# A new order of operations on GpSimd, TensorE and ScalarE in a windowed top-k attention block

**Trace summary.** One profiled execution on the slowest core, in us unless ns is written; L12 is line 12 of the kernel. 1 busy time (PEld: TensorE's weight loads), 2 busy tenths in 40 slices (PEclk: granted clock), 3 DMA queues, 4 the chain that ended last, 5 costly groups with the idle time before them and its releaser, 6 DMA issues.

```text
span 484.2 us, 19276 instructions
## 1 busy us (share of the span) xinstructions
PE 344.9 (71%) x6074; PEld 235.3 (49%) x6074; DVE 372.7 (77%) x3213; ACT 295.9 (61%) x969; POOL 269.8 (56%) x437
## 2 busy tenths in 40 slices
PE   3948677688767686766877776867686777768664
PEld 2524445465545454444654444545555544445553
DVE  5979978786988769797858879687969688796920
ACT  2656357665765566676657565666757575656853
POOL 2336465645645667566455567675656555676532
PEclk9967668975987779799778698797969786987955
DMA  8110101010010202010100202020101002020000
GB/s 269 31 69 3 68 4 48 35 41 33 19 60 5 73 5 73 5 46 33 41 33 5 73 5 73 5 73 5 50 23 46 33 5 73 5 73 7 7 7 12
DMA packets 20947, 19.07 MB, mean 39 GB/s; under 512 B 1984, under 2 KB 20544, under 8 KB 20928
## 3 DMA queue, kind: packets, MB, share of 16 engines
q1 hardware_dynamic: 20352, 17.31, 10.6%
q10 hardware_dynamic: 576, 1.52, 0.9%
HBM read 3.62 MB, written 2.10 MB: 12 GB/s over the span
## 4 chain that ended last, share of the span: by engine, by line
PE 39%; issue 27%; POOL 18%; ACT 9%; DVE 3%; DMA 2%; POOLq 2%; SPq 0%; ACTq 0%
POOL A L371 6%; PE bank L951 6%; PE bank L957 6%; PE bank L996 5%; PE bank L988 3%; POOL W L391 3%; PE bank L1027 3%; PE bank L952 2%; PE bank L1009 2%; PE bank L1050 2%; POOL Y L379 2%; DMA X<-x 2%; PE bank L1028 2%; PE bank L1017 2%; PE bank L972 2%
## 5 line engine op out<-in xcount | busy, mean ns | idle before, releaser
L838 DVE MATCH_REPLACE8 R<-top,R 128x67 f32<-128x67 f32 x768 | 154.7, 214 | 0.0
L574 ACT ACTIVATE WT<-bank 128x512 f32<-128x512 f32 x64 | 38.2, 597 | 137.3 <-PE bank L996 137.3
L835 DVE MAX8 top<-R 128x8 f32<-128x67 f32 x768 | 117.2, 216 | 0.0
L835 DVE MAX8 first<-S 128x8 f32<-128x67 f32 x256 | 39.7, 218 | 83.0 <-POOL W L391 75.3
L397 POOL TENSOR_TENSOR ND<-DEN,RD 128x128 f32<-128x128 f32 x32 | 14.6, 458 | 140.8 <-ACT DEN L586 140.8
L951 PE MATMUL bank<-KN,CO 128*32 128x268 f32 x512 | 54.5, 506 | 28.7 <-POOL A L371 20.1
L371 POOL TENSOR_TENSOR A<-Q,HM 128x512 f32 (+1 forms) x64 | 68.6, 1073 | 10.6 <-PE bank L957 6.9
L838 DVE MATCH_VALUE_LOAD R<-top,R 128x8 f32 x768 | 61.3, 80 | 0.0
L957 PE MATMUL bank<-KQ,A 128*32 128x67 f32 x2048 | 55.4, 266 | 0.0
L996 PE MATMUL bank<-CO,W 128*128 128x128 f32 x256 | 50.3, 330 | 6.1 <-POOL W L391 6.1
L1035 PE MATMUL bank<-X,CO 128*128 (+1 forms) x64 | 16.3, 339 | 49.8 <-ACT OUT L649 49.8
(11 more groups left out here) (127 smaller groups left out, 749.2 us busy)
## 6 DMA issues: line engine op xcount, KB each, us to landing
KQ<-Q SPq DMA_DIRECT2D x32, 160.0 KB, 2.1
KN<-QM SPq DMA_DIRECT2D x32, 160.0 KB, 2.1
HV<-HT SPq DMA_DIRECT2D x16, 160.0 KB, 2.1
X<-x SPq DMA_DIRECT2D x8, 256.0 KB, 7.7
out<-OUT SPq DMA_DIRECT2D x32, 64.0 KB, 1.5
CO<-consts ACTq DMA_DIRECT2D x1, 537.5 KB, 6.8
WE<-weights ACTq DMA_DIRECT2D x1, 449.0 KB, 4.4
WE<-weights ACTq DMA_DIRECT2D x1, 433.5 KB, 7.6
```

Of the source, the lines that this page charges most:

```text
L574: a.activation(WT[:, :, u].rearrange("p k g h t -> p k (g h t)"), pW[u], ACT.Copy, scale=1.0 / TAKEN).then_inc(wt_copied, 1)
L835: v.max(found[:, k], src[:, u, k]).then_inc(top8_found, 1)
L838: v.match_replace(R[:, u, k], found[:, k], src[:, u, k], TAKEN).then_inc(marked, 1)
```

**Starting point.**

- time, median of 3 runs: 488.34 us (486.49 to 497.57)
- profiled execution: its time, its span: 486.06 us, 484.2 us
- TensorE matmul busy: 344.9 us, 71%
- VectorE busy: 372.7 us, 77%
- ScalarE busy: 295.9 us, 61%
- GpSimd busy: 269.8 us, 56%
- mean granted TensorE clock: 0.804
- chain that ended last: PE 39%, issue 27%, POOL 18%, ACT 9%, DVE 3%

**Computes.**

```python
# x: 2 x 2048 x 128; 8 heads of 16; window 64, the 32 nearest keys are kept
h = layernorm(x) * (1 + ca) + sa
q, v = relu(h @ enc_q), relu(h @ enc_v)              # per head
dist = sqrt((metric * (k_window - q) ** 2).sum() + 1e-8)
topd, loc = the 32 smallest of the 64 distances
infl = exp(-topd); infl = infl / (infl.sum() + 1e-8)
context = infl @ v[loc]
context += (|q| > 0.2) * 0.1 * (q / |q|) @ (hebb_U @ hebb_V)
x = x + ga * (q * context) @ decoder
h = layernorm(x) * (1 + cb) + sb                     # LN2
x = x + gb * (real(ifft(fft(h) @ w)) + bias)
```

**Modification.** The order of calls in three engines' bodies changes; no operation is added or taken away.

```diff
--- before.py
+++ after.py
@@ -432,19 +432,19 @@
 
             def body(i, e):
                 weigh(2 * i - 1, 1 - e, 1)
+                expand(i + 1, 1 - e, 0)
                 distance(2 * i, 0)
                 expand(i + 1, 1 - e, 1)
                 if isinstance(i, int) and i == 0:
                     for w in range(AHEAD, B * UNITS):
                         squares(w)
+                if e == 1:
+                    hebbian(i - 1)
+                weigh(2 * i, e, 0)
+                distance(2 * i + 1, 1)
                 refined(i - 1)
-                weigh(2 * i, e, 0)
                 scaled(i - 1)
-                distance(2 * i + 1, 1)
                 gated(i - 1, 1 - e)
-                if e == 0:
-                    hebbian(i)
-                expand(i + 2, e, 0)
 
             for w in range(AHEAD):
                 squares(w)
@@ -452,7 +452,6 @@
             pool.wait_ge(cleared, 3)
             expand(0, 0, 0)
             expand(0, 0, 1)
-            expand(1, 1, 0)
             run(pool, body)
 
         @block.scalar
@@ -656,33 +655,33 @@
 
             def body(i, e):
                 scores(2 * i + 1, 1)
+                residual(i - 2)
                 centre(i - 2)
                 spread(i - 2)
+                ln_spread(i - 2)
                 weights_t(i - 1, 1)
-                ln_spread(i - 2)
+                rstd(i - 2)
                 ln_distance(2 * i, 0)
-                rstd(i - 2)
+                shift(i - 2)
                 distance(2 * i, 0)
-                shift(i - 2)
+                normed(i - 2)
                 influence(2 * i, 0)
-                normed(i - 2)
                 denominator(i - 1)
+                modulate(i - 2)
                 if isinstance(i, int) and i == 0:
                     hidden(1)
                     softplus(1)
                 scores(2 * i + 2, 0)
+                result(i - 2)
                 if e == 0:
                     query_norm(i)
                     values(i)
-                modulate(i - 2)
                 weights_t(i, 0)
+                ln_distance(2 * i + 1, 1)
                 if e == 0:
                     query_gate(i)
-                ln_distance(2 * i + 1, 1)
-                result(i - 2)
                 distance(2 * i + 1, 1)
                 influence(2 * i + 1, 1)
-                residual(i - 1)
 
             act.wait_ge(cleared, 2)
             run(act, body)
@@ -1053,23 +1052,23 @@
                              stop=True).then_inc(y_ready, 1)
 
             def body(i, e):
+                weights_t(2 * i - 1, 1 - e, 1)
+                context(i - 1)
+                normed_t(i - 2)
                 scores(i + 1, 1 - e, 0)
                 if isinstance(i, int) and i == 0:
                     hidden(1)
                     metric(1)
                     pe.wait_ge(q_ready, B * UNITS)
                     pe.wait_ge(setup_done, 1)
-                weights_t(2 * i - 1, 1 - e, 1)
-                context(i - 1)
-                normed_t(i - 2)
+                feed_forward(i - 2)
                 if e == 0:
                     norms(i)
                     values(i)
-                scores(i + 1, 1 - e, 1)
-                feed_forward(i - 2)
                 if isinstance(i, int) and i == 0:
                     pe.wait_ge(softplus_ready, 2)
                 weights_t(2 * i, e, 0)
+                scores(i + 1, 1 - e, 1)
                 attention(i - 1)
 
             scores(0, 0, 1)
```

**Effect.** The edit saved 12.3% of the run time.

The changed kernel takes 426.98 us (426.01 to 427.77, 4 runs) against 487.41 us before: ratio 0.877, 95% interval 0.873 to 0.880, 60.4 us less. The profiled execution took 427.77 us with a span of 425.9 us.

A forecast was written before the change was run, and what follows sets the result against it. The prediction took the loop over 32 pairs as the bound, with VectorE busiest but waiting for GpSimd's weighing. Of 2.4 us a pair (78 us), less 0.85, it kept 1.5 (48 us): 440 us, range 418 to 470.

The forecast's parts named there:

- Step one: VectorE in the loop over pairs: idle 2.6 us of a 12.98 us pair, 2.4 of it waiting for weighings.
- Step two: GpSimd: first weighing stands behind reciprocal, which waits 4.4 us a pair for denominators; moving it wins at most 78 us.
- Step three: TensorE: norms and values ahead of first-half transposes delay the second weighing 1.7 us every second pair, 0.85 on average.
- Step four: GpSimd: the reciprocal and gating chain, 3.1 us, moved behind weighings and distances, just fits before the next pair.
- The way to 500 us: ScalarE's LN2 waits for attention behind gating; weights, context, denominators become a 13.4 us ring, 500 us; chance of slower 0.09.

**Why the time came out in the range and the reason did not.**

The forecast was 440 us, 418 to 470; measured were 426.98 us, ratio 0.877.

**What happened.** Before, a pair took 13.46 us, because TensorE's body was a ring: first scores, transposes, a wait for ScalarE's copy of them, denominators and context, LN2's transpose, second scores, feed-forward, transposes, a wait for OUT (the finished rows, which ScalarE copies; 41.7 us of a stretch of 340), attention, a wait for GpSimd's expansion of the queries (18.1 us of the 340), and again the first scores. VectorE needs 10.6 us a pair, less than that ring. The change lets TensorE do ready work where it used to wait: transposes before the first scores, the second scores between the transposes and attention. In the same step it lets ScalarE send what TensorE needs for LN2, feed-forward and attention earlier. The ring then takes less than VectorE's search, and a pair takes VectorE's pace, 11.43 us. That this is the main cause is shown: TensorE's and ScalarE's new orders with GpSimd left as before took 442.3 us against 487.6, three quarters of the gain. Neither alone does it: TensorE's (with the feed-forward left late) took 477.4 us, ScalarE's 505.0 us. The last quarter came with GpSimd's new place for the expansions and the Hebbian part: with those added, and the reciprocal chain still in its old place, the kernel took 426.5 us. What GpSimd's new order would give with TensorE and ScalarE as before was not tried.

**Step one, right: VectorE's idle time is what can be won.** The forecast put it at 2.6 us of a pair of 12.98 us, of which 2.4 could be won. The change won 2.0 (13.46 to 11.43), and VectorE's instructions, 3% of the chain of waits that ended last before, are 79% of it now. What is left is mainly VectorE's wait for its own last step, 0.39 us a group. The 12.98 us were too short: the two pairs they were read from hold the one pair, of 25 between 111 and 445 us, that took 11.11 us. Over 17 pairs a pair took 13.46 us, and 2.8 of it were idle.

**Step two, wrong: "the weighing is late because its first half stands behind the reciprocal".** The trace of before said that VectorE waits for GpSimd's weighing, and that GpSimd waits 4.4 us a pair for the denominators in front of it. Both are true, but the place of the reciprocal was not what held the kernel: the denominators came late by the order on TensorE and ScalarE. With those two orders changed and GpSimd as before, the wait for denominators fell to 2.6 us a pair (59.2 us in 23 times). Moving the reciprocal chain alone gave 468.4 us, a third of the gain; VectorE's wait went over in part to the scores, and the weighing's to the exponentials. Putting the chain back in the changed kernel cost nothing (426.5 us). The forecast counted the new orders on TensorE and ScalarE only as a loss, where they gave 45.3 of the 60.4 us, and it left out that the expansion of the queries no longer stands behind the reciprocal and the gating. The chain of waits before gave a hint, TensorE 39% and VectorE 3%, but no more: GpSimd had 18%, and of the 27% called "issue" eleven stretches between 100 and 440 us, 53.8 us together, stand right before the reciprocal and are its wait. Only the runs decided it.

The Trainium skill's page "Perfetto Trace Analysis", section "Identifying the Most-Contended Engine", takes the engine with the highest occupancy for the one to optimize first. Here that was VectorE, at 77% before, though its instructions were 3% of the chain; what the change won was VectorE's idle time, without a change to VectorE. The same page's section "Optimization Strategy" says to find the gaps on that engine and what released them; that led to the weighing, one step of the way back, and the ring lay several steps behind it.

**Step three, wrong in what it costs: 0.85 us a pair given back because TensorE does the query norms and the values, a step of every second pair, ahead of the first half's transposes.** The delay is there: in the changed kernel the weighing, mostly that of the second half in every second pair, waits 1.7 us for ScalarE's exponentials (29.5 us in 17 times). But the marks (R) have two buffers, and VectorE asks for a weighing only when it comes back to the same half, a group later. With norms and values moved behind the transposes that wait fell to 5.2 us and the kernel took 425.2 us, no measurable difference. Without this term the forecast's sum would have been 78 us less instead of 48; measured were 60.4. So two errors partly cancelled: 27 us charged that did not arise, and a gain taken to be VectorE's whole wait. That the forecast came as near as 13 us is in part luck.

**Step four, not tested by itself: GpSimd's reciprocal and gating chain, 3.1 us, just fits before the next pair.** It did no harm: VectorE no longer waits for GpSimd. How close the other engines together are was tested: with one of VectorE's four rounds left out the kernel took 404.5 us in one run, 22.5 us less where 85 us of VectorE's work had gone, and VectorE then waited for the scores and the weighing. Which engine holds it there was not isolated.

**The way to 500 us**, a ring of 13.4 us because LN2 waits for attention behind the gating, did not open: ScalarE waited for attention twice, 0.6 us in all, and attention for the gating chain 6.9 us in nine waits, while VectorE waited only for its own last step. Its price was also off: against the measured 13.46 us a pair of before, a ring of 13.4 would have meant no change.

**The clock as another reason.** TensorE's granted clock in the stretch from 212 to 324 us rose from 0.83 to 0.91. But with norms and values behind the transposes it was 0.85 there, and the time was the same as with 0.91, while with only the reciprocal chain moved it was 0.86 at 468.4 us. The mean clock doesn't order these times. In the old order itself a low clock did cost time. Of the 13 pairs without norms and values between 111 and 445 us, the twelve at a mean granted clock of 0.62 to 0.87 took 12.5 to 13.0 us and the one at 1.00 took 11.11; of the twelve pairs with them, eight at 0.94 to 1.00 took 13.5 us and four at 0.75 to 0.84 took 14.9 to 15.2. An estimate from these: at full clock throughout, the old order would take 12.3 us a pair (the mean of 11.11 and 13.48), so that some 1.2 of the 2.0 us won are time that the low clock had added to the old order, and the new one hides. It rests on one pair of its kind, and no run held the clock fixed.

**What to carry to other kernels.**

When the busiest engine waits, its releaser may be the end of a ring that runs through another engine's program order; follow the chain of waits once round, look behind what it calls "issue", and sum one turn against the busiest engine's own work. Look at more than one turn: here neighbouring pairs closed through different engines. In a ring through an engine's in-order list, put ready work into the places where it waits, and change the engine that feeds it in the same step: either half alone gave 2% or lost 2 to 6% here. A delay in front of a double-buffered consumer can cost nothing: here 1.7 us did not; how long it may be was not measured.

**What the runs showed of the hardware.**

TensorE's clock changed between neighbouring pairs of the kernel before. From 285.5 to 291 us the granted clock was 1.00 (2.4 GHz), and the eight score matmuls of L951 took 0.66 us; from 299 to 307 us it was 0.50 (1.2 GHz), and the same eight took 1.12 us. Just before the low stretch TensorE had waited 1.97 us for OUT and, after the attention, 1.03 us for the expansion. Between 111 and 445 us, after the longer of the two waits for OUT, 1.97 us, the next eight score matmuls took 1.12 us in ten of 13 pairs; after the shorter, 1.34 us, they took 0.66 us in eleven of 13. That the waits bring the clock down is not shown: the two kinds of pairs differ in other work too, and after the same waits of 1.97 and 1.03 us the pair from 217.79 us ran at 1.00 throughout. Once VectorE set the pace, a granted clock of 0.85 or 0.91 in the stretch from 212 to 324 us gave the same time.

VectorE and GpSimd work at the same time for longer after the change (104.25 and 78.78 us busy in 112, so at least 71 us together; before, 89.85 and 67.96, at least 46), and VectorE's instructions took no longer: MATCH_REPLACE8 214 ns before and 213 after, MAX8 216 and 215. The Trainium skill's page "SBUF — State Buffer", section "Who interferes with whom", states that a VectorE instruction with at most one SBUF input, outside the two-port modes, doesn't contend with GpSimd; these numbers agree.
